# A chain of small matrix products: g and v passed on in two halves, and one add in four moved from VectorE to GpSimd

## The chip, the core and the metric

The kernel runs on one core of a Trainium2 chip. The metric is the device time of one launch in microseconds (us). The engines of the core are TensorE (PE in the profile; its weight loads stand apart as PEld), VectorE (DVE), ScalarE (ACT), GpSimd (POOL) and SyncE (SP, which issues the DMAs).

## The reference, cut to what matters

The input x has 512 images of 16 channels of 64x64, float32. Layer 0, in which the change lies, takes the logarithm of every symmetric 64x64 matrix, mixes the channels and takes the exponential; layers 1 to 3 are convolutions in the forms shown in the full reference.

```python
def reference(x, L0_conv_weights, ...):
    # layer 0
    g = _gn(x)                                   # group norm, 8 groups of 2 channels
    logs = _sym_matfunc(g, lambda w: jnp.log(jnp.maximum(w, EPS)))   # 512*16 matrices of 64x64
    mixed = jnp.einsum('ic,bcmn->bimn', sparsemax(L0_conv_weights), logs)
    x = x + _sym_matfunc(mixed, jnp.exp)
    # layers 1 to 3
    x = x + _L1_conv_ref(_gn(x), ...)
    x = x + _L2_conv_ref(_gn(x), ...)
    x = x + _L3_conv_ref(_gn(x), ...)
```

## The kernel before

`build` runs five parts one after the other: `group_statistics`, `spectral_log`, `mix_channels`, `spectral_exp` and `conv_layers`. Only `spectral_log` and its helper `crossed_product` are changed.

**What spectral_log does.** No eigenvectors are computed: 16 steps of a composite polynomial, with the coefficients of `Plan.LOG_STEPS`, give the logarithm through matrix products. With X the matrix that is worked on, one step k is

- Y = X·X (on PE into PSUM `ps`), g = Y + h·I (VectorE, L543, to SBUF `G`);
- g·g (PE into PSUM `pg`), v = g·g + d·I (VectorE, L547, to SBUF `V`);
- X·v (PE into `ps`), the next X = c·(X·v) (ScalarE, L515, to SBUF `X`);
- beside that a sum: S gets ± g (GpSimd, L392) and weight·g·g (VectorE, L553, read from `pg`).

In every fourth step (k % 4 == 3) X is also made symmetric: PE computes v·X into `pg` as well, ScalarE holds half of X·v (`XV`, L513), and VectorE adds the two halves into X (L560). PE may write v·X into `pg` only when L553 has read g·g there, so it waits for `v_summed`. At the end of a group the two partial sums `S[0]` and `S[1]` are joined (L567, L568, L398) with a piece turned by DMA, multiplied by X once more and stored.

**Tiling.** A lot is two images: a tile of 128 partitions by W = 1024 columns holds 32 matrices of 64x64, and fills two PSUM banks of 512 columns. A group is LOTS = 2 lots, worked on in turn, so there are 128 groups, in a loop on every engine. `crossed_product` is 64 matrix products of 64x64, four of them on different quarters of the array at a time; the j loop goes over the 8 columns blocks of each bank, so each value of j takes a 64-column block from both banks. It starts with a `pe.nop`, which carries the wait.

**Order.** The orders on the engines are written out by hand. In a step PE does: Y of lot 0, Y of lot 1, g·g of lot 0, g·g of lot 1, X·v of lot 0, X·v of lot 1 (L464 to L472), in a loop `pe.Fori` over four steps inside one over the four quarters of a group. VectorE does g of lots 0 and 1, v of lots 0 and 1, then the two sums L553. GpSimd does the two adds L392. The engines hand over by semaphores that count up: `product_ready`, `g_ready`, `v_ready`, `x_ready`, `g_summed`, `v_summed`, one of each for each lot. `G` and `V` have one buffer for each lot: g of step k+1 waits until GpSimd has added g of step k (`g_summed`).

Of the kernel before, what the change touches and what calls it, by code (L numbers as in the profile page):

```python
# [7 lines left out]
ALU = mybir.AluOpType  # L8
# [3 lines left out]
P = 128  # L12
# [4 lines left out]
LOT = 2  # L17
# [275 lines left out]
def spectral_log(nc, x, stats, logs):  # L293

    B = x.shape[0]
    GROUPS = B // (LOT * LOTS)
    STEPS = len(Plan.LOG_STEPS)  # L300
    LOG_EPS = math.log(LOG_FLOOR)
    SYM = 4
    rows, _, constant = square_plan()
    x_v, logs_v = lot_view(x), lot_view(logs)

    with ExitStack() as ctx:
        def sb(name, shape):
            return ctx.enter_context(nc.sbuf_tensor(name, shape, F32))
# [40 lines left out]
        stored = sems("log_stored")  # L349
        block = ctx.enter_context(nc.Block())  # L350

        CONSTS = 2
# [23 lines left out]
        @block.gpsimd  # L376
        def _(pool):
            build_identity(pool, ident, const_step, ident_ready)
            pool.wait_ge(ident_ready, 1)
            pool.tensor_scalar(half_constant[:, :], ident[:, :], 0.5 * constant, None, ALU.mult).then_inc(consts, 1)  # L380
            pool.tensor_scalar(floor[:, :], ident[:, :], LOG_EPS, None, ALU.mult).then_inc(consts, 1)  # L381
            for l in range(LOTS):
                pool.memset(credit[:, l:l + 1], 0.0).then_inc(stored[l], 1)
            pool.wait_ge(consts, CONSTS)

            def step(g, k):
                to = S[(k + 1) % 2]
                for l in range(LOTS):
                    pool.wait_ge(g_ready[l], g * STEPS + k + 1)
                    if k > 0:  # L390
                        pool.wait_ge(v_summed[l], g * STEPS + k)
                    pool.tensor_tensor(to[:, l, :], half_constant[:, :] if k == 0 else to[:, l, :], G[:, l, :],  # L392
                                       ALU.add if rows[k][3] else ALU.subtract).then_inc(g_summed[l], 1)

            def end(g):
# [57 lines left out]
        @block.tensor  # L453
        def _(pe):
            pe.wait_ge(ident_ready, 1)

            def transpose(g, l):
                pe.wait_ge(xs_ready[l], g + 1)
                lot_product(pe, ps[l], xs[:, l], ident).then_inc(product_ready[l], 1)

            def steps(g):
                with pe.Fori(0, STEPS // SYM) as q:
                    with pe.Fori(0, SYM) as j:
                        for l in range(LOTS):  # L464
                            pe.wait_ge(x_ready[l], g * XS + q * SYM + j + 1)
                            crossed_product(pe, ps[l], X[:, l], X[:, l]).then_inc(product_ready[l], 1)
                        for l in range(LOTS):
                            pe.wait_ge(g_ready[l], g * STEPS + q * SYM + j + 1)
                            crossed_product(pe, pg[l], G[:, l], G[:, l]).then_inc(product_ready[l], 1)
                        for l in range(LOTS):  # L470
                            pe.wait_ge(v_ready[l], g * STEPS + q * SYM + j + 1)
                            crossed_product(pe, ps[l], X[:, l], V[:, l]).then_inc(product_ready[l], 1)  # L472
                    for l in range(LOTS):
                        pe.wait_ge(v_summed[l], g * STEPS + q * SYM + SYM)
                        crossed_product(pe, pg[l], V[:, l], X[:, l]).then_inc(product_ready[l], 1)

            def end(g, more):
                if more:
                    for l in range(LOTS):
                        pe.wait_ge(x_ready[l], g * XS + XS)  # L480
                        transpose(g + 1, l)
                for l in range(LOTS):
                    pe.wait_ge(x_ready[l], g * XS + XS)
                    pe.wait_ge(l_ready[l], g + 1)
                    lot_product(pe, pg[l], X[:, l], V[:, l]).then_inc(product_ready[l], 1)

            for l in range(LOTS):
                transpose(0, l)
            with pe.Fori(0, GROUPS - 1) as g:
                steps(g)  # L490
                end(g, True)
            steps(GROUPS - 1)
            end(GROUPS - 1, False)

        @block.scalar
        def _(act):
# [12 lines left out]
            def step(g, k, more):  # L509
                for l in range(LOTS):  # L510
                    act.wait_ge(product_ready[l], count_xv(g, k))
                    if k % SYM == SYM - 1:
                        nc.scalar.mul(XV[:, l, :], ps[l][:, :], 0.5 * rows[k][2]).then_inc(xv_held[l], 1)  # L513
                    else:
                        nc.scalar.mul(X[:, l, :], ps[l][:, :], rows[k][2]).then_inc(x_ready[l], 1)  # L515
                if more:
                    a = k % 8 * 2
                    normalise(g + 1, k // 8, a, a + 2)
# [10 lines left out]
        def _(dve):  # L529
# [7 lines left out]
            def step(g, k):  # L537
                h, d, _, _, weight = rows[k]
                for l in range(LOTS):
                    dve.wait_ge(product_ready[l], count_y(g, k))  # L540
                    if k > 0:
                        dve.wait_ge(g_summed[l], g * STEPS + k)
                    nc.vector.scalar_tensor_tensor(G[:, l, :], ident[:, :], h, ps[l][:, :],  # L543
                                                   ALU.mult, ALU.add).then_inc(g_ready[l], 1)
                for l in range(LOTS):
                    dve.wait_ge(product_ready[l], count_gg(g, k))
                    nc.vector.scalar_tensor_tensor(V[:, l, :], ident[:, :], d, pg[l][:, :],  # L547
                                                   ALU.mult, ALU.add).then_inc(v_ready[l], 1)
                to = S[k % 2]
                for l in range(LOTS):  # L550
                    if k > 0:
                        dve.wait_ge(g_summed[l], g * STEPS + k)
                    nc.vector.scalar_tensor_tensor(to[:, l, :], pg[l][:, :], weight,  # L553
                                                   half_constant[:, :] if k == 0 else to[:, l, :],
                                                   ALU.mult, ALU.add).then_inc(v_summed[l], 1)
                if k % SYM == SYM - 1:
                    for l in range(LOTS):
                        dve.wait_ge(product_ready[l], count_vx(g, k))
                        dve.wait_ge(xv_held[l], g * (STEPS // SYM) + k // SYM + 1)
                        nc.vector.scalar_tensor_tensor(X[:, l, :], pg[l][:, :], 0.5 * rows[k][2], XV[:, l, :],  # L560
                                                       ALU.mult, ALU.add).then_inc(x_ready[l], 1)

            def end(g, more):
# [961 lines left out]
```

## Time and profile before

| | us |
|---|---|
| median of 3 runs | 27791.17 (27782.34 to 27796.05) |
| the profiled execution | 27786.92 |
| its span, first to last instruction | 27785.0 |
| VectorE busy in the span | 21803.4 (78%) |
| TensorE matmuls busy in the span | 23793.0 (86%) |
| GpSimd busy in the span | 12096.8 (44%) |
| `spectral_log` in the span, about | 340 to 19114 |

All times in the rows below are from the one profiled execution. "Busy" is the time in which an engine ran at least one instruction; waits, branches and semaphore instructions are not in it. PEld is the load of the stationary matrix of each product; a load overlaps the matmul before it.

### The profile page before, as it was taken

What the parts mean: (1) busy time and instruction counts of PE and PEld (TensorE: products, weight loads), DVE (VectorE), ACT (ScalarE), POOL (GpSimd) and SP (SyncE); (2) the same over time, 40 slices, a digit from 0 to 9 for tenths busy, and PEclk for the clock granted to TensorE, in tenths of its full rate; (3) what the DMA queues carried; (4) which work ended last, traced back from release to release, by engine and by line L of the source; (5) the groups of instructions that cost most, each with busy time, mean ns of one, the idle gap of its engine ahead of it and who ended that gap; (6) DMA issues with size and microseconds to landing.
All of it is one profiled execution on the core that took longest, in us unless ns stands there. A gap on an engine that the chain in (4) does not pass through costs nothing. (4 is left out here: it accounts for less than half of the span.)

```text
span 27785.0 us, 2162331 instructions
## 1 busy us (share of the span) xinstructions
PE 23793.0 (86%) x1020938; PEld 19134.4 (69%) x1020938; DVE 21803.4 (78%) x24054; ACT 8297.3 (30%) x12290; POOL 12096.8 (44%) x7491
## 2 busy tenths in 40 slices
PE   4888888888888888888888888887799989999998
PEld 3888888888888888888888888884588833333333
DVE  8888888888888888888888888884466655555555
ACT  1222223222222223222222223221233333333333
POOL 2555555555555555555555555551255510000000
PEclk9999999999999999999999999998999999999999
DMA  5000000000000000000000000005888722211221
GB/s 204 18 17 19 19 19 15 19 19 19 18 17 19 19 19 15 19 19 19 17 17 19 19 19 15 19 19 231 246 163 163 163 52 50 48 48 48 49 50 46
DMA packets 3411801, 1414.71 MB, mean 51 GB/s; under 512 B 3288544, under 2 KB 3288864, under 8 KB 3387168
## 3 DMA queue, kind: packets, MB, share of 16 engines
q1 hardware_dynamic: 3411744, 1413.99, 20.2%
q8 instruction: 32, 0.52, 0.0%
q14 instruction: 25, 0.20, 0.0%
HBM read 809.67 MB, written 536.90 MB: 48 GB/s over the span
## 5 line engine op out<-in xcount | busy, mean ns | idle before, releaser
L392 POOL TENSOR_TENSOR log_S<-log_S,log_G 128x1024 f32<-128x1024 f32 x3840 | 9039.8, 2376 | 6985.8 <-DVE log_G L543 6985.8
L515 ACT ACTIVATE log_X<-log_ps 128x1024 f32<-128x1024 f32 x3072 | 3147.8, 1025 | 10472.2 <-PE log_ps L115 10314.8
L115 PE MATMUL log_pg<-log_G 64*64 64x64 f32 x262144 | 4766.8, 223 | 1252.6 <-DVE log_G L543 1251.8
L543 DVE SCALAR_TENSOR_TENSOR log_G<-log_ident,log_ps 128x1024 f32<-128x1024 f32 x4096 | 4817.0, 1217 | 1046.7 <-PE log_ps L115 1046.7
L115 PEld LDWEIGHTS log_pg<-log_G 64*64 64x64 f32 x262144 | 4385.3, 137 | 1630.2 <-issue 1474.0
L547 DVE SCALAR_TENSOR_TENSOR log_V<-log_ident,log_pg 128x1024 f32<-128x1024 f32 x4096 | 4827.5, 1219 | 543.4 <-PE log_pg L115 543.4
L115 PE MATMUL log_ps<-log_V,log_X 64*64 64x64 f32 x262144 | 4736.8, 222 | 589.3 <-DVE log_V L547 586.7
L115 PEld LDWEIGHTS log_ps<-log_V,log_X 64*64 64x64 f32 x262144 | 4359.3, 136 | 960.4 <-issue 805.9
L115 PE MATMUL log_ps<-log_X 64*64 64x64 f32 x262144 | 4463.4, 221 | 612.9 <-ACT log_X L515 370.4
L115 PEld LDWEIGHTS log_ps<-log_X 64*64 64x64 f32 x262144 | 4199.1, 134 | 877.2 <-issue 831.6
L553 DVE SCALAR_TENSOR_TENSOR log_S<-log_pg,log_S 128x1024 f32<-128x1024 f32 x3840 | 4510.0, 1216 | 0.0
L1194 PE MATMUL net_ps<-net_PAD,net_main 128*128 128x512 f32 x6144 | 3016.5, 634 | 292.1 <-POOL net_PAD L1097 292.1
L1194 PEld LDWEIGHTS net_ps<-net_PAD,net_main 128*128 128x128 f32 x6144 | 1137.5, 196 | 1912.4 <-issue 1566.0
L1091 POOL COPY net_PAD<-net_PAD 128x16 f32<-128x16 f32 x512 | 109.8, 215 | 4903.7 <-ACT net_PAD L1240 4903.6
L513 ACT ACTIVATE log_XV<-log_ps 128x1024 f32<-128x1024 f32 x1024 | 1049.2, 1025 | 2611.4 <-PE log_ps L115 2557.0
L504 ACT ACTIVATE log_xs<-log_xin,log_stat 128x64 f32<-128x64 f32 x4096 | 1553.8, 429 | 13.4 <-POOL log_floor L381 13.4
L1202 PE MATMUL net_ps<-net_PAD,net_circ 32*32 32x512 f32 x12288 | 1454.0, 602 | 0.0
L560 DVE SCALAR_TENSOR_TENSOR log_X<-log_pg,log_XV 128x1024 f32<-128x1024 f32 x1024 | 1206.3, 1220 | 221.9 <-PE log_pg L115 221.9
L892 ACT ACTIVATE exp_E<-exp_ps 128x512 f32<-128x512 f32 x1536 | 834.2, 601 | 1651.3 <-PE exp_ps L151 1651.0
L1366 DVE TENSOR_TENSOR net_X<-net_ps,net_X 128x1024 f32<-128x1024 f32 x256 | 313.6, 1225 | 1232.6 <-PE net_ps L1194 1232.6
L151 PE MATMUL exp_ps<-exp_E 64*64 64x64 f32 x65536 | 1161.2, 221 | 68.4 <-issue 54.1
L151 PEld LDWEIGHTS exp_ps<-exp_E 64*64 64x64 f32 x65536 | 1101.5, 134 | 115.7 <-issue 110.0
(158 smaller groups left out, 20168.2 us busy)
## 6 DMA issues: line engine op xcount, KB each, us to landing
stat_X<-in_x SPq DMA_DIRECT2D x64, 2048.0 KB, 10.7
log_xin<-in_x SPq DMA_DIRECT2D x512, 256.0 KB, 3.2
logs<-log_F SPq DMA_DIRECT2D x512, 256.0 KB, 3.4
mix_src<-logs SPq DMA_DIRECT2D x64, 2048.0 KB, 12.9
mixed<-mix_dst SPq DMA_DIRECT2D x64, 2048.0 KB, 7.3
exp_M<-mixed SPq DMA_DIRECT2D x512, 256.0 KB, 4.5
exp_XR<-in_x SPq DMA_DIRECT2D x512, 256.0 KB, 4.1
x<-exp_OUT SPq DMA_DIRECT2D x512, 256.0 KB, 4.1
```

Source lines behind the costliest of these rows:

```text
L115: last = pe.matmul(psum[there, cols], lhsT[rows, cols], rhs[rows, cols], start=True, stop=True)
L151: last = pe.matmul(psum[there, out], lhsT[rows, cols], rhs[rows, cols], start=True, stop=True)
L392: pool.tensor_tensor(to[:, l, :], half_constant[:, :] if k == 0 else to[:, l, :], G[:, l, :], ALU.add if rows[k][3] else ALU.subtract).the ...
L504: ins = nc.scalar.activation(xs[:, l, cols], xin[:, l, cols], ACT.Identity, bias=stat[:, l, b, CG + j:CG + j + 1], scale=stat[:, l, b, j:j ...
L513: nc.scalar.mul(XV[:, l, :], ps[l][:, :], 0.5 * rows[k][2]).then_inc(xv_held[l], 1)
L515: nc.scalar.mul(X[:, l, :], ps[l][:, :], rows[k][2]).then_inc(x_ready[l], 1)
L543: nc.vector.scalar_tensor_tensor(G[:, l, :], ident[:, :], h, ps[l][:, :], ALU.mult, ALU.add).then_inc(g_ready[l], 1)
L547: nc.vector.scalar_tensor_tensor(V[:, l, :], ident[:, :], d, pg[l][:, :], ALU.mult, ALU.add).then_inc(v_ready[l], 1)
L553: nc.vector.scalar_tensor_tensor(to[:, l, :], pg[l][:, :], weight, half_constant[:, :] if k == 0 else to[:, l, :], ALU.mult, ALU.add).then ...
L560: nc.vector.scalar_tensor_tensor(X[:, l, :], pg[l][:, :], 0.5 * rows[k][2], XV[:, l, :], ALU.mult, ALU.add).then_inc(x_ready[l], 1)
L1194: last = pe.matmul(outs[r], main[r][:, j - 1, dx, :], pads[r][:, 1:1 + BLOCKS, dx:dx + N], start=(dx == 0), stop=(dx == TAPS - 1))
L1202: pe.matmul(outs[r][there], circ[rows, j - 1, dx, there], pads[r][rows, first:first + BLOCKS, dx:dx + N], start=False, stop=False)
```

## The change

`G` and `V` are still one buffer for each lot, but VectorE writes each in two instructions. Part 0 is the first 256 columns of each of the two banks (j = 0 to 3 of `crossed_product`), part 1 the other 256 of each. Each part counts `g_ready` or `v_ready` up by one, and PE waits before each half of the product. The products that wait for nothing new (Y and v·X) are issued in two halves as well, with a second `pe.nop`.

In step k % 4 == 1 for lot 0, and in step k % 4 == 2 for lot 1, the sum's weight·g·g is no longer read from PSUM by VectorE (L553). There v is scaled: V = weight·g·g + D with D = d·weight·I from SBUF, GpSimd adds the whole of V to S after its two adds of g, the constant that starts S (`half_constant`, now one for each lot) is lessened by what D brought in, and the factor with which ScalarE takes X·v is divided by weight (`factor`). The next v of that lot waits until GpSimd has read the old one.

```diff
+def halves_of(t, part):
+    return t.rearrange("p (b n) -> p b n", b=LOT)[:, :, part * BANK // 2:(part + 1) * BANK // 2]
-def crossed_product(pe, psum, lhsT, rhs):
+def crossed_product(pe, psum, lhsT, rhs, part):
     pe.nop(nofuse=True)
-    for j in range(CG):
+    for j in range(part * CG // 2, (part + 1) * CG // 2):
...
+    POOLED = (1, 2)
...
-        half_constant = sb("log_half_constant", [P, W])
+        half_constant = sb("log_half_constant", [P, LOTS, W])
+        D = sb("log_D", [P, LOTS, STEPS // SYM, W])
...
+        PARTS = 2
+        def pooled(l, k):
+            return k % SYM == POOLED[l]
+        def factor(l, k):
+            return rows[k][2] / (rows[k][4] if pooled(l, k) else 1.0)
...
                 for l in range(LOTS):
-                    pool.wait_ge(g_ready[l], g * STEPS + k + 1)
+                    pool.wait_ge(g_ready[l], PARTS * (g * STEPS + k + 1))
...
+                for l in range(LOTS):
+                    if pooled(l, k):
+                        pool.wait_ge(v_ready[l], PARTS * (g * STEPS + k + 1))
+                        pool.wait_ge(g_summed[l], g * STEPS + k)
+                        pool.tensor_tensor(S[k % 2][:, l, :], S[k % 2][:, l, :], V[:, l, :], ALU.add
+                                           ).then_inc(v_summed[l], 1)
...
                             pe.wait_ge(x_ready[l], g * XS + q * SYM + j + 1)
-                            crossed_product(pe, ps[l], X[:, l], X[:, l]).then_inc(product_ready[l], 1)
+                            crossed_product(pe, ps[l], X[:, l], X[:, l], 0)
+                            crossed_product(pe, ps[l], X[:, l], X[:, l], 1).then_inc(product_ready[l], 1)
                         for l in range(LOTS):
-                            pe.wait_ge(g_ready[l], g * STEPS + q * SYM + j + 1)
-                            crossed_product(pe, pg[l], G[:, l], G[:, l]).then_inc(product_ready[l], 1)
+                            pe.wait_ge(g_ready[l], PARTS * (g * STEPS + q * SYM + j) + 1)
+                            crossed_product(pe, pg[l], G[:, l], G[:, l], 0)
+                            pe.wait_ge(g_ready[l], PARTS * (g * STEPS + q * SYM + j) + 2)
+                            crossed_product(pe, pg[l], G[:, l], G[:, l], 1).then_inc(product_ready[l], 1)
...
-                    nc.vector.scalar_tensor_tensor(G[:, l, :], ident[:, :], h, ps[l][:, :],
-                                                   ALU.mult, ALU.add).then_inc(g_ready[l], 1)
+                    for part in range(PARTS):
+                        nc.vector.scalar_tensor_tensor(halves_of(G[:, l, :], part), halves_of(ident[:, :], part), h,
+                                                       halves_of(ps[l][:, :], part),
+                                                       ALU.mult, ALU.add).then_inc(g_ready[l], 1)
                 for l in range(LOTS):
                     dve.wait_ge(product_ready[l], count_gg(g, k))
-                    nc.vector.scalar_tensor_tensor(V[:, l, :], ident[:, :], d, pg[l][:, :],
-                                                   ALU.mult, ALU.add).then_inc(v_ready[l], 1)
+                    if k > 0 and pooled(l, k - 1):
+                        dve.wait_ge(v_summed[l], g * STEPS + k)
+                    for part in range(PARTS):
+                        to, base, square = (halves_of(a, part) for a in (
+                            V[:, l, :], D[:, l, k // SYM, :] if pooled(l, k) else ident[:, :], pg[l][:, :]))
...
                 to = S[k % 2]
                 for l in range(LOTS):
+                    if pooled(l, k):
+                        continue
```

X·v is split on PE as g·g is, with `v_ready`; v·X as Y is.

## Rows read from the trace of the kernel before

**Rows 1.** The page: the span, and busy time of engines (share, instructions).

```profile
span 27785.0 us, 2162331 instructions
PE 23793.0 (86%) x1020938; PEld 19134.4 (69%) x1020938; DVE 21803.4 (78%) x24054; ACT 8297.3 (30%) x12290; POOL 12096.8 (44%) x7491
```

**Rows 2.** Groups of spectral_log: line, form, xcount | busy us, mean ns | idle before, releaser.

```profile
L392 POOL TENSOR_TENSOR log_S<-log_S,log_G 128x1024 f32<-128x1024 f32 x3840 | 9039.8, 2376 | 6985.8 <-DVE log_G L543 6985.8
L515 ACT ACTIVATE log_X<-log_ps 128x1024 f32<-128x1024 f32 x3072 | 3147.8, 1025 | 10472.2 <-PE log_ps L115 10314.8
L543 DVE SCALAR_TENSOR_TENSOR log_G<-log_ident,log_ps 128x1024 f32<-128x1024 f32 x4096 | 4817.0, 1217 | 1046.7 <-PE log_ps L115 1046.7
L547 DVE SCALAR_TENSOR_TENSOR log_V<-log_ident,log_pg 128x1024 f32<-128x1024 f32 x4096 | 4827.5, 1219 | 543.4 <-PE log_pg L115 543.4
L560 DVE SCALAR_TENSOR_TENSOR log_X<-log_pg,log_XV 128x1024 f32<-128x1024 f32 x1024 | 1206.3, 1220 | 221.9 <-PE log_pg L115 221.9
```

**Rows 3.** Timeline of an ordinary step: start, length of the run, engine, xcount, idle before.

```profile
10012.65 2.35 DVE L543 SCALAR_TENSOR_TENSOR log_G<-log_ident,log_ps 128x1024 f32<-128x1024 f32 x2 [0.59 <-PE log_ps L115]
10013.95 4.70 POOL L392 TENSOR_TENSOR log_S<-log_S,log_G 128x1024 f32<-128x1024 f32 x2 [3.10 <-DVE log_G L543]
10013.98 2.18 PEld L115 LDWEIGHTS log_pg<-log_G 64*64 64x64 f32 x128 [0.64 <-issue]
10015.23 2.35 DVE L547 SCALAR_TENSOR_TENSOR log_V<-log_ident,log_pg 128x1024 f32<-128x1024 f32 x2 [0.24 <-PE log_pg L115]
10016.57 2.18 PEld L115 LDWEIGHTS log_ps<-log_V,log_X 64*64 64x64 f32 x128 [0.41 <-issue]
10017.50 2.35 DVE L553 SCALAR_TENSOR_TENSOR log_S<-log_pg,log_S 128x1024 f32<-128x1024 f32 x2
10017.82 2.15 ACT L515 ACTIVATE log_X<-log_ps 128x1024 f32<-128x1024 f32 x2 [4.99 <-PE log_ps L115]
10019.10 2.04 PEld L115 LDWEIGHTS log_ps<-log_X 64*64 64x64 f32 x128 [0.35 <-issue]
10020.44 2.35 DVE L543 SCALAR_TENSOR_TENSOR log_G<-log_ident,log_ps 128x1024 f32<-128x1024 f32 x2 [0.59 <-PE log_ps L115]
```

**Rows 4.** Timeline, PE's weight loads alone: X·v of lot 0, then of lot 1.

```profile
10016.57 1.05 PEld L115 LDWEIGHTS log_ps<-log_V,log_X 64*64 64x64 f32 x64 [0.41 <-issue]
...
10017.70 1.05 PEld L115 LDWEIGHTS log_ps<-log_V,log_X 64*64 64x64 f32 x64
```

**Rows 5.** Timeline of a step with k % 4 == 3, from its first g to the next.

```profile
10028.24 2.35 DVE L543 SCALAR_TENSOR_TENSOR log_G<-log_ident,log_ps 128x1024 f32<-128x1024 f32 x2 [0.60 <-PE log_ps L115]
...
10033.10 2.35 DVE L553 SCALAR_TENSOR_TENSOR log_S<-log_pg,log_S 128x1024 f32<-128x1024 f32 x2
...
10034.53 2.09 PEld L115 LDWEIGHTS log_pg<-log_X,log_V 64*64 64x64 f32 x128 [0.18 <-issue]
...
10035.86 2.36 DVE L560 SCALAR_TENSOR_TENSOR log_X<-log_pg,log_XV 128x1024 f32<-128x1024 f32 x2 [0.42 <-PE log_pg L115]
10037.20 2.19 PEld L115 LDWEIGHTS log_ps<-log_X 64*64 64x64 f32 x128 [0.59 <-issue]
...
10038.54 2.35 DVE L543 SCALAR_TENSOR_TENSOR log_G<-log_ident,log_ps 128x1024 f32<-128x1024 f32 x2 [0.32 <-PE log_ps L115]
```

**Rows 6.** Timeline in spectral_exp: 512-column VectorE instructions from PSUM, loads of a half product.

```profile
20407.31 0.68 DVE L904 SCALAR_TENSOR_TENSOR exp_R<-exp_ps,exp_R 128x512 f32<-128x512 f32 x1
20407.91 2.47 DVE L908 SCALAR_TENSOR_TENSOR exp_C<-exp_ps,exp_c 128x512 f32<-128x512 f32 x4
...
20406.91 0.59 PEld L151 LDWEIGHTS exp_ps<-exp_H,exp_U 64*64 64x64 f32 x32 [0.24 <-issue]
```

**Rows 7.** Timeline of a group's end and of the first step after it.

```profile
10107.34 2.84 DVE L568 TENSOR_TENSOR log_V<-log_S,log_ST 128x512 f32<-128x512 f32 x1
...
10115.93 2.34 DVE L543 SCALAR_TENSOR_TENSOR log_G<-log_ident,log_ps 128x1024 f32<-128x1024 f32 x2
...
10117.25 3.16 PEld L115 LDWEIGHTS log_pg<-log_G 64*64 64x64 f32 x128 [2.34 <-issue]
...
10124.74 2.35 DVE L543 SCALAR_TENSOR_TENSOR log_G<-log_ident,log_ps 128x1024 f32<-128x1024 f32 x2 [0.60 <-PE log_ps L115]
```

**Rows 8.** Stages: busy us (xcount) of PE, PEld, DVE, ACT, POOL, granted clock, DMA share, GB/s.

```profile
340.00:19114.00 18774.00, 16129.04 (x884898) 15000.14 (x884898) 16693.23 (x14364) 5556.89 (x8201) 10303.03 (x4367) 0.99 0.09 20
```

More of the change, by code:

```diff
@@ L379, in _ @@
             pool.wait_ge(ident_ready, 1)
-            pool.tensor_scalar(half_constant[:, :], ident[:, :], 0.5 * constant, None, ALU.mult).then_inc(consts, 1)
+            for l in range(LOTS):
+                share = sum(rows[k][1] * rows[k][4] for k in range(STEPS) if pooled(l, k))
+                pool.tensor_scalar(half_constant[:, l, :], ident[:, :], 0.5 * (constant - share), None, ALU.mult
+                                   ).then_inc(consts, 1)
+                for q in range(STEPS // SYM):
+                    _, d, _, _, weight = rows[q * SYM + POOLED[l]]
+                    pool.tensor_scalar(D[:, l, q, :], ident[:, :], d * weight, None, ALU.mult).then_inc(consts, 1)
             pool.tensor_scalar(floor[:, :], ident[:, :], LOG_EPS, None, ALU.mult).then_inc(consts, 1)
@@ L388, in step @@
                 for l in range(LOTS):
-                    pool.wait_ge(g_ready[l], g * STEPS + k + 1)
+                    pool.wait_ge(g_ready[l], PARTS * (g * STEPS + k + 1))
                     if k > 0:
                         pool.wait_ge(v_summed[l], g * STEPS + k)
-                    pool.tensor_tensor(to[:, l, :], half_constant[:, :] if k == 0 else to[:, l, :], G[:, l, :],
+                    pool.tensor_tensor(to[:, l, :], half_constant[:, l, :] if k == 0 else to[:, l, :], G[:, l, :],
                                        ALU.add if rows[k][3] else ALU.subtract).then_inc(g_summed[l], 1)
+                for l in range(LOTS):
+                    if pooled(l, k):
[3 more added lines that the diff above has]
+                                           ).then_inc(v_summed[l], 1)
             def end(g):
@@ L512, in step @@
                     if k % SYM == SYM - 1:
-                        nc.scalar.mul(XV[:, l, :], ps[l][:, :], 0.5 * rows[k][2]).then_inc(xv_held[l], 1)
+                        nc.scalar.mul(XV[:, l, :], ps[l][:, :], 0.5 * factor(l, k)).then_inc(xv_held[l], 1)
                     else:
-                        nc.scalar.mul(X[:, l, :], ps[l][:, :], rows[k][2]).then_inc(x_ready[l], 1)
+                        nc.scalar.mul(X[:, l, :], ps[l][:, :], factor(l, k)).then_inc(x_ready[l], 1)
                 if more:
@@ L542, in step @@
                         dve.wait_ge(g_summed[l], g * STEPS + k)
-                    nc.vector.scalar_tensor_tensor(G[:, l, :], ident[:, :], h, ps[l][:, :],
-                                                   ALU.mult, ALU.add).then_inc(g_ready[l], 1)
+                    for part in range(PARTS):
+                        nc.vector.scalar_tensor_tensor(halves_of(G[:, l, :], part), halves_of(ident[:, :], part), h,
+                                                       halves_of(ps[l][:, :], part),
+                                                       ALU.mult, ALU.add).then_inc(g_ready[l], 1)
                 for l in range(LOTS):
                     dve.wait_ge(product_ready[l], count_gg(g, k))
-                    nc.vector.scalar_tensor_tensor(V[:, l, :], ident[:, :], d, pg[l][:, :],
-                                                   ALU.mult, ALU.add).then_inc(v_ready[l], 1)
+                    if k > 0 and pooled(l, k - 1):
[4 more added lines that the diff above has]
+                        if pooled(l, k):
+                            nc.vector.scalar_tensor_tensor(to, square, weight, base,
+                                                           ALU.mult, ALU.add).then_inc(v_ready[l], 1)
+                        else:
+                            nc.vector.scalar_tensor_tensor(to, base, d, square,
+                                                           ALU.mult, ALU.add).then_inc(v_ready[l], 1)
                 to = S[k % 2]
                 for l in range(LOTS):
+                    if pooled(l, k):
+                        continue
                     if k > 0:
@@ L553, in step @@
                     nc.vector.scalar_tensor_tensor(to[:, l, :], pg[l][:, :], weight,
[L554 removed]
+                                                   half_constant[:, l, :] if k == 0 else to[:, l, :],
                                                    ALU.mult, ALU.add).then_inc(v_summed[l], 1)
@@ L559, in step @@
                         dve.wait_ge(xv_held[l], g * (STEPS // SYM) + k // SYM + 1)
-                        nc.vector.scalar_tensor_tensor(X[:, l, :], pg[l][:, :], 0.5 * rows[k][2], XV[:, l, :],
+                        nc.vector.scalar_tensor_tensor(X[:, l, :], pg[l][:, :], 0.5 * factor(l, k), XV[:, l, :],
                                                        ALU.mult, ALU.add).then_inc(x_ready[l], 1)
```

11 lines of the change are left out of this document (7 added, 4 removed).

## The prediction, made before the changed kernel was run

> **What bounds the kernel now.** I read the page first: VectorE is busy 78% of the span, PE's matmuls 86% [rows 1], so neither is plainly the limit. Then the stages: in the 18,774 us of spectral_log VectorE is busy 89% (16,693), GpSimd 55%, at a granted clock of 0.99, that is, the upper of PE's levels, 2.4 GHz [rows 8]. Then the timeline of one step, which repeats: from g to g 10012.65, 10020.44, 10028.24, a lap of 7.80 us [rows 3, 5]. The reader is to follow one lap in it. VectorE starts g of lot 0 at 0 (10012.65); PE's loads of g·g start at 1.33, when that instruction is over (1.22, [rows 2]) and 0.12 more; v starts at 2.58, 0.20 after the 64 loads of lot 0 (1.05, as in [rows 4]); both v's end at 4.93 (15.23 + 2.35). X·v of lot 1 starts 0.12 later, its loads last 1.05 [rows 4]; PE then needs 0.35 until Y of the next step (18.75 to 19.10), and from there to the next g it is 1.34 [rows 3]. Sum: 4.93 + 0.12 + 1.05 + 0.35 + 1.34 = 7.79. ScalarE's X is no later: it is there at 18.84 (17.82 + 1.02), and PE could start on it 0.12 later, at 18.96, but starts at 19.10. So the 0.35 is PE's own turn round its loop.
>
> So the lap is a chain of hand-overs, in which PE and VectorE wait for whole tiles of each other. VectorE is idle 0.59 + 0.24 a lap [rows 3]; the sums L553 (2.35) lie beside X·v, X and Y and set nothing.
>
> In a step with k % 4 == 3 the lap is 10.30 (10028.24 to 10038.54), and another chain sets it: v·X waits until L553 of lot 0 has read PSUM (33.10 + 1.22 = 34.32, loads at 34.53), then X (35.86), Y (37.20), g (38.54) [rows 5].
>
> **The halves.** Prices: a 512-column instruction of VectorE from two PSUM banks of 256 columns takes 0.68, and four in a row 2.47, so each starts 0.597 after the one before ((2.47 - 0.68) / 3) [rows 6]. A whole one is followed after 1.13 (2.35 - 1.22) [rows 2, 3]. A split therefore costs VectorE 2 × 0.597 - 1.13 = 0.06, four of them 0.25 a step. The 32 loads of a half product, started after a wait, last 0.59 [rows 6].
>
> An ordinary lap in the new order, from the first half of g of lot 0 at 0. VectorE's four halves of g start at 0, 0.60, 1.19, 1.79, and it is free at 2.39. PE starts the first half of g·g at 0.68 + 0.12 = 0.80, the second when the second half of g is there (0.597 + 0.68 + 0.12 = 1.40); it is done at 1.40 + 0.59 + 0.20 = 2.19. VectorE is still on g of lot 1 until 2.39, so v starts then and no earlier: of the 0.4 by which g·g comes earlier than 2.58, 0.2 is used. g·g of lot 1: second half at 1.79 + 0.68 + 0.12 = 2.59, done at 3.38, before VectorE wants it (3.58). So VectorE runs eight halves without a gap, and the last ends at 7 × 0.597 + 0.68 = 4.86, hardly before the 4.93 of now. What is gained comes behind it: only half a product is left to do, 0.59 for 1.05.
>
> New lap: 4.86 + 0.12 + 0.59 + 0.35 + 1.34 + 0.05 = 7.31; gain 0.49. The 0.05 is the second nop in Y, which no row shows. Between two products' loads lie at most 0.08, a wait in it (13.98 + 1.05 to 15.11 in a lap where PE waited for g of lot 1); so it is between 0 and 0.08. I take 0.05, as the nop has nothing to wait for but must still be passed. X of lot 0 is ready at 2.39 + 0.597 + 0.68 + 0.12 + 0.59 + 0.20 + 1.02 = 5.60, before PE's turn (5.57 + 0.35). VectorE's work in the lap is 8 × 0.597 + 2 × 1.13 = 7.04, so it is free 0.27 before the next g.
>
> The lap with k % 4 == 3: L553 of lot 0 starts after the eight halves, at 4.78, and ends at 6.00; v·X 6.12, X 1.33 + 0.05 later, Y 1.34 later, g 1.34 + 0.05 later: 10.23, gain 0.07. The halves do little where the whole sum is waited for.
>
> **The moved add.** It takes 1.13 from VectorE in two steps of four. In those laps VectorE would have been idle 0.27 anyway, and L553 of k % 4 == 1 and 2 releases nobody but GpSimd; so I cost it at nothing. The cover is that 0.27: were the chain shorter than 7.04, the two adds would be worth up to the difference. On GpSimd, adds follow each other after 2.33 (4.70 - 2.376 [rows 2, 3]). In a lap with three: g's adds start when both halves of g are there, at 1.36, the third ends at about 8.4. The next lap's first add wants to start at 7.31 + 1.36 = 8.67, so nothing queues up, in two such laps in a row too. The new wait of v on GpSimd is for step k+1 at 7.31 + 2.39 = 9.70, after 8.4; behind it on VectorE stand the rest of v and the sums, none held. Scaling v by weight changes operands (D for the identity), not the form of the instruction.
>
> GpSimd beside VectorE has a price in this kernel: L568, with two SBUF inputs, took 2.84 under GpSimd's add [rows 7]. The halves of g and v and L553 have one input from PSUM, and ran 1.22 beside GpSimd's adds [rows 2, 3]. I take no cost.
>
> **Against it from the skill.** What the rows show is that VectorE's next instruction starts 0.08 before the end of the last [rows 6]. The Trainium skill, "VectorE: DVE Perf Modes", section "The DRAIN you can't avoid", says that the next operation does not start until the pipeline is empty. By that rule every half would cost its full duration and the time would come out higher than before; it is the slower rival below. By the rows the sum stands as above.
>
> **Sum.** Ordinary laps: 3072 / 2 = 1536; laps with k % 4 == 3: 1024 / 2 = 512 [rows 2]. Gain 1536 × 0.49 + 512 × 0.07 = 789. Against the profiled execution: 27,786.9 - 789 = 26,998 (its span is 1.9 shorter). The median of the runs is 4 above it: 27,002. Of the 128 first laps of a group some are longer because PE is at the lower level, 1.2 GHz, after the end of a group (10115.93 to 10124.74, 128 loads in 3.16 for 2.18 [rows 3, 7]); their gain could be 0.49 less or more, ± 63 in all.
>
> **Rivals.**
>
> - PE's sequencer in the way: each half waits for a value of its own, worked out from three loop counters. PE's turn round the loop is 0.35 where a plain hand-over is 0.12, so such work can take 0.23. If one such piece a lap is not covered: gain 0.26, 1536 × 0.26 + 36 = 435, time 27,356. For it: the 0.35. Against: the waits for the first half find PE idle anyway, and the second half of g·g has 0.2 to spare.
> - The chain is shorter than I make it (Y's nop free, 0.1 of the turn covered since PE runs half a product): lap 7.17, gain 1536 × 0.63 + 36 = 1004, time 26,787. The floor is VectorE's 7.04 in the laps without a moved add.
> - Slower: halves don't overlap on VectorE, 0.68 from start to start. Then eight take 5.44; ordinary lap 5.44 + 0.12 + 0.59 + 0.35 + 1.39 = 7.89, longer by 0.09; with k % 4 == 3, L553 ends at 6.66, lap 10.89, longer by 0.59. 1536 × 0.09 + 512 × 0.59 = 440: time 28,231. It decides from a start to start of 0.65 on (four laps have 3 × 7 + 8 = 29 such distances on their chains; 29 × 0.053 eats the 1.54 gained in them). The four of [rows 6] speak against it; for it, that those write contiguous tiles and these every second run of 256 columns. The skill's rule named above is this rival.
> - No change: something takes the 6.2 a group back, such as PE at the lower level more often. One visit costs about 1 (3.16 for 2.18 in one pair of products [rows 3, 7]), so it would take six in a group. PE's waits grow shorter in the new lap, which speaks against it. Time 27,790.
>
> **Chances.** My sum 0.66, sequencer 0.14, shorter chain 0.08, halves that don't overlap 0.07, no change 0.05. Within 0.2% (56 us, about what a measurement of this kernel can tell from no change) only the last: faster 0.88, same 0.05, slower 0.07. My sum's own range is 26,890 to 27,130 (0.07 a lap for nop and turn, 63 for the first laps). The range for 8 in 10 reaches from the shorter chain to the sequencer: 26,780 to 27,350.
>
> **What would show it.** The halves of g and v: 8192 of each, 0.68 each, 0.60 apart; v 2.4 after g; no idle VectorE from g to the last v; loads of X·v in runs of 32, the last run 0.12 after VectorE; laps of 7.31 and 10.23; GpSimd busy some 2,400 longer (1024 adds of 2.376), its adds as long as before; VectorE idle before g about 0.3 in laps without a moved add, and 1.4 with one. I am wrong if v waits for g·g, if PE starts a half much later than 0.12 after its wait, if halves of VectorE lie more than 0.6 apart, or if laps with a moved add are shorter than those without.

## The result and the profile after

The changed kernel takes 26,705.4 us (median of four runs, 26,700.6 to 26,709.4), the kernel before 27,791.7 (27,782.3 to 27,796.1): a ratio of 0.9609, interval 0.9593 to 0.9626. It is faster, as forecast, but by 1,086 us instead of 789, and the time lies 75 below the range's low end. The profiled execution took 26,702.6.

The page's span and busy times, and the groups that answer to [rows 1] and [rows 2]:

```profile
span 26700.7 us, 2182820 instructions
...
PE 24324.1 (91%) x1020938; PEld 20147.5 (75%) x1020938; DVE 20970.2 (79%) x31222; ACT 8295.4 (31%) x12290; POOL 14490.3 (54%) x8524
...
L416 POOL TENSOR_TENSOR log_S<-log_S,log_G 128x1024 f32<-128x1024 f32 x3840 | 9027.0, 2372 | 3509.5 <-DVE log_G L580 3394.3
...
L580 DVE SCALAR_TENSOR_TENSOR log_G<-log_ident,log_ps 128x512 f32<-128x512 f32 x8192 | 5077.3, 682 | 1349.1 <-PE log_ps L121 1329.6
...
L594 DVE SCALAR_TENSOR_TENSOR log_V<-log_ident,log_pg 128x512 f32<-128x512 f32 x6144 | 3835.6, 678 | 1.8 <-PE log_pg L121 1.8
...
L422 POOL TENSOR_TENSOR log_S<-log_S,log_V 128x1024 f32<-128x1024 f32 x1024 | 2430.2, 2373 | 0.0
```

The halves of g take 0.682 and those of v 0.678; v, before which VectorE was idle 543 us [rows 2], is waited for no more (1.8). GpSimd's new adds (L422) take 2,430, its old ones as long as before. The stage spectral_log, to be set against [rows 8]; columns as there:

```profile
340.00:18027.00 17687.00, 16645.64 (x884907) 16005.98 (x884907) 15862.17 (x21532) 5557.38 (x8202) 12700.20 (x5400) 1.00 0.09 22
```

The granted clock is 1.00 where it was 0.99; both are PE's upper level. From its first instruction to its last, its start included, the stage takes 18,643.8 before (343.0 to 18,986.9 in the timeline) and 17,542.3 after (343.2 to 17,885.5), 1,101.5 less. The rest of the program is 17 longer (27,785.0 − 18,643.8 = 9,141.2; 26,700.7 − 17,542.3 = 9,158.4).

Timeline of an ordinary step of after, k % 4 == 1, with a moved add in lot 0; columns as in [rows 3]:

```profile
9999.74 2.48 DVE L580 SCALAR_TENSOR_TENSOR log_G<-log_ident,log_ps 128x512 f32<-128x512 f32 x4
...
10000.54 2.38 PEld L121 LDWEIGHTS log_pg<-log_G 64*64 64x64 f32 x128
...
10002.13 1.28 DVE L591 SCALAR_TENSOR_TENSOR log_V<-log_pg,log_D 128x512 f32<-128x512 f32 x2
...
10003.33 1.27 DVE L594 SCALAR_TENSOR_TENSOR log_V<-log_ident,log_pg 128x512 f32<-128x512 f32 x2
...
10004.31 1.03 ACT L551 ACTIVATE log_X<-log_ps 128x1024 f32<-128x1024 f32 x1 [4.29 <-PE log_ps L121]
...
10004.52 1.21 DVE L602 SCALAR_TENSOR_TENSOR log_S<-log_pg,log_S 128x1024 f32<-128x1024 f32 x1
...
10005.55 2.14 PEld L121 LDWEIGHTS log_ps<-log_X 64*64 64x64 f32 x128 [0.25 <-issue]
...
10005.75 2.37 POOL L422 TENSOR_TENSOR log_S<-log_S,log_V 128x1024 f32<-128x1024 f32 x1
...
10006.89 2.48 DVE L580 SCALAR_TENSOR_TENSOR log_G<-log_ident,log_ps 128x512 f32<-128x512 f32 x4 [1.15 <-PE log_ps L121]
```

And PE's loads in the same step, the second half of X·v of lot 1:

```profile
10004.72 0.59 PEld L121 LDWEIGHTS log_ps<-log_V,log_X 64*64 64x64 f32 x32
```

The reader is to see VectorE without a gap from 9999.74 to 10004.60 (v starts at 2.39; the last half ends at 4.86), the last 32 loads 0.12 behind it, over at 10005.31, Y only 0.24 after that, and g 1.34 after Y: a lap of 7.15 (10006.89 − 9999.74). VectorE is idle 1.15 before the next g, since it does one sum (L602) where it did two.

The step with k % 4 == 3, which answers to [rows 5], and the g of the step after the next one:

```profile
10014.05 2.48 DVE L580 SCALAR_TENSOR_TENSOR log_G<-log_ident,log_ps 128x512 f32<-128x512 f32 x4 [1.16 <-PE log_ps L121]
...
10018.84 2.35 DVE L602 SCALAR_TENSOR_TENSOR log_S<-log_pg,log_S 128x1024 f32<-128x1024 f32 x2
...
10020.17 2.19 PEld L121 LDWEIGHTS log_pg<-log_X,log_V 64*64 64x64 f32 x128 [0.55 <-issue]
...
10021.51 2.36 DVE L609 SCALAR_TENSOR_TENSOR log_X<-log_pg,log_XV 128x1024 f32<-128x1024 f32 x2 [0.32 <-PE log_pg L121]
...
10022.89 2.15 PEld L121 LDWEIGHTS log_ps<-log_X 64*64 64x64 f32 x128 [0.53 <-issue]
...
10024.23 2.48 DVE L580 SCALAR_TENSOR_TENSOR log_G<-log_ident,log_ps 128x512 f32<-128x512 f32 x4 [0.36 <-PE log_ps L121]
...
10031.38 2.48 DVE L580 SCALAR_TENSOR_TENSOR log_G<-log_ident,log_ps 128x512 f32<-128x512 f32 x4
```

This lap is 10.18; the lap behind it (10024.23 to 10031.38), which has no moved add, is 7.15, just like the one that has.

The first step of a group, against [rows 7]:

```profile
9960.87 2.47 DVE L580 SCALAR_TENSOR_TENSOR log_G<-log_ident,log_ps 128x512 f32<-128x512 f32 x4
9961.67 2.38 PEld L121 LDWEIGHTS log_pg<-log_G 64*64 64x64 f32 x128 [1.80 <-issue]
...
9968.08 2.48 DVE L580 SCALAR_TENSOR_TENSOR log_G<-log_ident,log_ps 128x512 f32<-128x512 f32 x4
```

A lap of 7.21, where it was 8.81; the 128 loads take the 2.38 of any other step. The lower clock, 1.2 GHz, is granted in the first lap of 79 groups of 127 before and of one after (269.6 us of spectral_log in all, then 3.4). Before, those 79 laps took 8.75 on average and the other 48 took 7.82; the 126 after at the upper clock took 7.20.

Mean laps over all 128 groups, before and after: ordinary 7.80 and 7.16 (1,408 laps: 897 us saved); first of a group 8.41 and 7.24 (128: 150); k % 4 == 3 inside a group 10.32 and 10.17 (384: 56); the last with the group's end 20.30 and 20.12 (127: 23). Against that, the first g of the stage is at 392.3 instead of 367.7, since GpSimd builds nine more constants ahead of it. Eight of them are D, in two runs of four; timeline of GpSimd at the stage's start:

```profile
349.70 11.31 POOL L404 TENSOR_SCALAR log_D<-log_ident 128x1024 f32<-128x1024 f32 x4
...
363.94 11.31 POOL L404 TENSOR_SCALAR log_D<-log_ident 128x1024 f32<-128x1024 f32 x4
```

Together 897 + 150 + 56 + 23 − 25 = 1,101, the stage's 1,101.5; less the 17 of the rest, the 1,084 by which the spans differ.

### The profile page after: what moved, and what is told of

It reads as the page before. It is cut to its first block and busy times, and to the rows that moved or that the text cites. A ratio compares the mean times of both kernels' runs of the same rounds, so it can differ in the third digit from the quotient of the medians.

```text
span 26700.7 us, 2182820 instructions
## 1 busy us (share of the span) xinstructions
PE 24324.1 (91%) x1020938; PEld 20147.5 (75%) x1020938; DVE 20970.2 (79%) x31222; ACT 8295.4 (31%) x12290; POOL 14490.3 (54%) x8524
## 5 line engine op out<-in xcount | busy, mean ns | idle before, releaser
L580 DVE SCALAR_TENSOR_TENSOR log_G<-log_ident,log_ps 128x512 f32<-128x512 f32 x8192 | 5077.3, 682 | 1349.1 <-PE log_ps L121 1329.6
L121 PE MATMUL log_pg<-log_G 64*64 64x64 f32 x262144 | 5093.8, 223 | 216.5 <-DVE log_G L580 215.2
L121 PE MATMUL log_ps<-log_V,log_X 64*64 64x64 f32 x262144 | 5094.0, 223 | 2.6 <-issue 2.6
L121 PEld LDWEIGHTS log_pg<-log_G 64*64 64x64 f32 x262144 | 4806.5, 134 | 313.1 <-issue 230.3
L121 PEld LDWEIGHTS log_ps<-log_V,log_X 64*64 64x64 f32 x262144 | 4806.0, 134 | 93.0 <-issue 2.9
L594 DVE SCALAR_TENSOR_TENSOR log_V<-log_ident,log_pg 128x512 f32<-128x512 f32 x6144 | 3835.6, 678 | 1.8 <-PE log_pg L121 1.8
L602 DVE SCALAR_TENSOR_TENSOR log_S<-log_pg,log_S 128x1024 f32<-128x1024 f32 x2816 | 3342.1, 1212 | 0.0
L422 POOL TENSOR_TENSOR log_S<-log_S,log_V 128x1024 f32<-128x1024 f32 x1024 | 2430.2, 2373 | 0.0
L121 PE MATMUL log_pg<-log_X,log_V 64*64 64x64 f32 x65536 | 1173.9, 221 | 225.0 <-DVE log_S L602 225.0
L121 PEld LDWEIGHTS log_pg<-log_X,log_V 64*64 64x64 f32 x65536 | 1078.6, 134 | 320.2 <-issue 280.3
```

The source lines that it names most:

```text
L422: pool.tensor_tensor(S[k % 2][:, l, :], S[k % 2][:, l, :], V[:, l, :], ALU.add).then_inc(v_summed[l], 1)
L580: nc.vector.scalar_tensor_tensor(halves_of(G[:, l, :], part), halves_of(ident[:, :], part), h, halves_of(ps[l][:, :], part), ALU.mult, ALU ...
L594: nc.vector.scalar_tensor_tensor(to, base, d, square, ALU.mult, ALU.add).then_inc(v_ready[l], 1)
```

## The experiments

The theory after the result: the lap is the predicted chain, with two terms too large (PE's turn, Y's nop), and the halves do everything; the moved add brings nothing and costs its constants at the start. Rivals: the moved add is what shortens the laps or keeps PE at its upper clock; one pair of halves alone does it.

**Halves without the moved add.** No square is moved, and the eight constants that scale v (D) are not built.

```diff
 def pooled(l, k):
-    return k % SYM == POOLED[l]
+    return False
```

> The changed kernel without the moved add: g and v in halves as there, but VectorE does L553's sum for both lots in every step, and the tiles D are not built. Theory (an ordinary lap is the chain of eight VectorE halves, half a product, PE's turn and Y, 7.16 us; VectorE's own work in a lap, 8 x 0.597 + 2 x 1.13 = 7.04, lies under it): the laps stay at 7.16 with and without a sum moved, VectorE is idle only about 0.1 before g in each of them; GpSimd starts some 25 us earlier because it builds ten constants less (2.8 us each). Time 26,680, within 25. Rival (VectorE's load sets the lap, the moved add is a good part of the gain): laps of k % 4 == 1 and 2 grow by 0.3 or more, 1024 of them: 27,010 or later.

Measured: 26,686.1, ratio 0.9601 (0.9585 to 0.9617), some 19 less than with both parts. Its timeline, two g's and the sums between:

```profile
10005.06 2.48 DVE L576 SCALAR_TENSOR_TENSOR log_G<-log_ident,log_ps 128x512 f32<-128x512 f32 x4 [0.36 <-PE log_ps L121]
...
10009.85 2.35 DVE L598 SCALAR_TENSOR_TENSOR log_S<-log_pg,log_S 128x1024 f32<-128x1024 f32 x2
...
10012.22 2.48 DVE L576 SCALAR_TENSOR_TENSOR log_G<-log_ident,log_ps 128x512 f32<-128x512 f32 x4
```

The lap is 7.16 with both sums on VectorE. The first g is at 369.7, not 392.3. So the moved add shortens no lap, and the constants cost 23 us before the stage can begin.

**The moved add without halves.**

```diff
-for part in range(PARTS):
-    nc.vector.scalar_tensor_tensor(halves_of(G[:, l, :], part), ...)
+nc.vector.scalar_tensor_tensor(G[:, l, :], ident[:, :], h, ps[l][:, :], ...)
...
-    pe.wait_ge(g_ready[l], PARTS * (g * STEPS + q * SYM + j) + 1)
-    crossed_product(pe, pg[l], G[:, l], G[:, l], 0)
-    pe.wait_ge(g_ready[l], PARTS * (g * STEPS + q * SYM + j) + 2)
-    crossed_product(pe, pg[l], G[:, l], G[:, l], 1).then_inc(product_ready[l], 1)
+    pe.wait_ge(g_ready[l], g * STEPS + q * SYM + j + 1)
+    crossed_product(pe, pg[l], G[:, l], G[:, l]).then_inc(product_ready[l], 1)
```

and the same for v.

> The changed kernel with g and v in one piece each and whole products on PE, only the moved add kept. Theory (L553 lies beside X.v, X and Y and sets nothing): laps of 7.80 and 10.30 as before the change, some 25 us more at the start for the constants: 27,815, within 25 of it. Rival (the add relieves VectorE where it is needed): 0.2 or more off the laps with a moved add, 1024 x 0.2: 27,610 or less.

Measured: 27,824.4, ratio 1.0011 (1.0001 to 1.0021). Laps stay at 7.80 and 10.32; 80 of 127 groups have a first lap at the lower clock, where 79 had before. Alone, the moved add costs about 30 us. The rival that credits it is out.

**Halves of v alone** (g whole, as in the diff above) and then **halves of g alone** (v whole).

> The changed kernel with g in one piece (one VectorE instruction, one wait on PE), v in halves, the moved add kept. Theory: v starts 2.58 after g as before the change, its last half ends at 2.58 + 3 x 0.597 + 0.68 = 5.05; then 0.12 + 0.59 + 0.24 + 1.34: lap 7.34, 0.18 over the changed kernel; laps with k % 4 == 3 0.19 over it. 26,705 + 1536 x 0.18 + 512 x 0.19 = 27,079. If PE is at its lower level again at the start of groups, up to 90 more. Rival (the halves of g carry the gain, those of v only give back what VectorE pays for them): lap near 7.8.

> The changed kernel with v in one piece, g in halves, the moved add kept. Theory: v starts at 2.39, both v's end at 2.39 + 1.13 + 1.22 = 4.74; then 0.12, a whole product 1.05, PE's turn 0.35 as before the change, 1.34: lap 7.60, 0.44 over the changed kernel; with k % 4 == 3 about as there. 26,705 + 1536 x 0.44 = 27,380. Here PE's turn should be 0.35 again and not 0.24, since it follows a whole product. Rival as in the run with v in halves: lap near 7.16.

Measured: 27,197.7 (0.9786, 0.9770 to 0.9802) and 27,427.4 (0.9869, 0.9853 to 0.9885). Timeline with v in halves, from X·v's loads:

```profile
9999.96 1.19 PEld L121 LDWEIGHTS log_ps<-log_V,log_X 64*64 64x64 f32 x64
...
10001.39 2.14 PEld L121 LDWEIGHTS log_ps<-log_X 64*64 64x64 f32 x128 [0.25 <-issue]
...
10002.73 2.35 DVE L578 SCALAR_TENSOR_TENSOR log_G<-log_ident,log_ps 128x1024 f32<-128x1024 f32 x2 [1.16 <-PE log_ps L121]
```

And with g in halves:

```profile
10000.40 2.48 DVE L579 SCALAR_TENSOR_TENSOR log_G<-log_ident,log_ps 128x512 f32<-128x512 f32 x4 [0.63 <-PE log_ps L121]
...
10004.13 2.18 PEld L121 LDWEIGHTS log_ps<-log_V,log_X 64*64 64x64 f32 x128 [0.55 <-issue]
...
10006.66 2.04 PEld L121 LDWEIGHTS log_ps<-log_X 64*64 64x64 f32 x128 [0.34 <-issue]
...
10008.00 2.48 DVE L579 SCALAR_TENSOR_TENSOR log_G<-log_ident,log_ps 128x512 f32<-128x512 f32 x4 [1.72 <-PE log_ps L121]
```

Ordinary laps of 7.36 and 7.60 (medians) were measured, 7.34 and 7.60 expected: v's halves save 0.44, g's 0.20, together 0.64. In laps with k % 4 == 3 the halves of g alone do best: 10.10, against 10.37 with v's alone and 10.17 with both. With v in halves PE's turn is 0.25, with v whole 0.34, near the 0.35 of [rows 3]. In both kernels PE still issues X·v as two half products; with v whole the second has no wait of its own, and its 32 loads follow the first 32 at once. So the turn depends on whether the last 32 loads come after a wait of their own. Both kernels took more than expected: 119 and 47. In spectral_log itself they lie 426 and 653 above the changed kernel (expected 374 and 675); the convolution stage, which no edit touches, is 73 and 66 longer, and in it PE was at the lower clock for 582 and 568 us instead of 506 to 516. Why is open. The laps hold the argument.

**Why the turn is shorter.** PE's sequencer works ahead of its loads. Sequencer rows of before, around the end of the inner loop (duration in ns, then first and last time):

```profile
L463 PEldq ALU_OP  x1: 36/36/36, 10018.5 to 10018.5; - x1
...
L463 PEldq COMPARE_BRANCH  x1: 208/208/208, 10018.6 to 10018.6; - x1
...
L463 PEldq FUSED_REGOPS  x1: 153/153/153, 10018.8 to 10018.8; - x1
```

And of after:

```profile
L493 PEldq ALU_OP  x1: 32/32/32, 10004.9 to 10004.9; - x1
...
L493 PEldq COMPARE_BRANCH  x1: 207/207/207, 10005.0 to 10005.0; - x1
...
L493 PEldq FUSED_REGOPS  x1: 147/147/147, 10005.3 to 10005.3; - x1
```

From the loop's first register operation to Y it is 0.65 both times (10018.45 to 10019.10, 10004.91 to 10005.55). Before, it begins 0.30 ahead of the end of the loads (18.75); now 0.40 ahead (10005.31). The medians over all laps but those with k % 4 == 3 are the same. More of the same work lies under the loads, so 0.24 of it stays visible for 0.35. What lets the sequencer come to it earlier behind a wait for 32 loads than behind one for 64 is not shown. Four kernels try this from both sides: the loop taken away, and work put into it at two places.

**Inner loop written out, in after and in before.**

```diff
-with pe.Fori(0, SYM) as j:
+for j in range(SYM):
```

> The changed kernel with PE's inner loop over four steps written out, so that no branch and no loop counter lies between X.v of one step and Y of the next; all else as it is. Theory (Y waits for PE's own turn round its loop, not for X): X of lot 0 is there 5.60 after g, Y can start at 5.72 for 5.81 now: lap 7.07 for 7.16, just above VectorE's own 7.04. 1536 x 0.09 = 138: 26,567, spectral_log 17,405 for 17,542. Rival (Y waits for X, or the longer code has to be fetched): 26,705 or more.

> The kernel before the change with PE's inner loop over four steps written out, nothing else. Theory: Y starts 0.12 after X, at 18.96 for 19.10 in the lap shown: lap 7.66 for 7.80; 1536 x 0.14 = 215: 27,576, spectral_log 18,430 for 18,644. Rival (the 0.35 between the last loads of X.v and Y is not the loop): no change, 27,791.

Measured: 38,528 (1.3863) and 37,680 (1.3555). The pages' rows of the queue that brings in instructions (packets, MB, share), for after, and then for the two kernels, which have the same row:

```profile
q8 instruction: 32, 0.52, 0.0%
```

```profile
q8 instruction: 7952, 130.29, 1.6%
```

And the timeline of the first of the two, loads only:

```profile
10001.52 1.15 PEld L121 LDWEIGHTS log_ps<-log_V,log_X 64*64 64x64 f32 x69 [1.46 <-issue]
...
10005.81 1.15 PEld L121 LDWEIGHTS log_pg<-log_X,log_V 64*64 64x64 f32 x71 [2.32 <-issue]
```

Against their own counterparts with the loop, these are 44% and 36% more. The loop written out is fetched again and again, and PE stops in the middle of a product: the last 69 of 128 loads come after 1.46 us of nothing, the last 71 of the next 128 after 2.32. In spectral_log PE was also at the lower clock for 6,240 and 4,570 us; what share of the loss that is, no run separates. The expected gains of some 140 and 220 us are not seen, and the question of a lap without the turn is not answered by it.

**Two nops at the top of the loop, or inside Y.** Both add two instructions of PE without a wait or a result, ahead of the wait for X of lot 0, or between the halves of its Y:

```diff
 for l in range(LOTS):
+    if l == 0:                        # first kernel
+        pe.nop(nofuse=True); pe.nop(nofuse=True)
     pe.wait_ge(x_ready[l], g * XS + q * SYM + j + 1)
     crossed_product(pe, ps[l], X[:, l], X[:, l], 0)
+    if l == 0:                        # second kernel
+        pe.nop(nofuse=True); pe.nop(nofuse=True)
     crossed_product(pe, ps[l], X[:, l], X[:, l], 1).then_inc(product_ready[l], 1)
```

> The changed kernel with two empty nops of PE more in each step, before its wait for X of lot 0. Theory (Y of lot 0 is held by PE's own turn round its loop, about 0.65 from the last product it has issued, and X is there before): each nop is paid in full, 0.05 to 0.1 each, in all 2048 laps but a little less in those with k % 4 == 3: 26,705 + 200 to 400. Rival (Y waits for X): X is later than the turn, so up to 0.1 is hidden, 26,705 to 26,760.

> The changed kernel with the same two nops in another place: between the two halves of Y of lot 0, where PE has 64 products of 64x64 queued up. Theory (a nop that has nothing to wait for is free while PE's queue is ahead; so was the second nop in Y, for which the forecast took 0.05): 26,705 within 25. Rival (each nop costs its 0.05 to 0.1 wherever it stands): 26,705 + 200 to 400, as at the top.

Measured: 26,855.6 (0.9663, 0.9647 to 0.9680) and 26,711.4 (0.9612, 0.9596 to 0.9628). At the top they cost 150 us, less than the 200 to 400 expected, since a nop is only about 0.04. But they are paid in full: ordinary laps 7.240 for 7.164, those with k % 4 == 3 10.27 for 10.17 (1,408 × 0.076 + 384 × 0.094 = 143). Timeline of that kernel:

```profile
10003.35 2.38 PEld L121 LDWEIGHTS log_ps<-log_V,log_X 64*64 64x64 f32 x128
...
10006.06 2.07 PEld L121 LDWEIGHTS log_ps<-log_X 64*64 64x64 f32 x128 [0.32 <-issue]
...
10007.40 2.48 DVE L583 SCALAR_TENSOR_TENSOR log_G<-log_ident,log_ps 128x512 f32<-128x512 f32 x4
```

The turn has grown from 0.25 to 0.32. Inside Y the same two nops leave the laps at 7.16 to 7.17: there they are hidden behind loads that PE has queued. So the turn still sets when Y starts, and Y's second nop is free.

**The moved add in another place.** If the halves leave only the laps with k % 4 == 3 on the chain through L602, the sum to move is that of k % 4 == 3, for both lots, except in the last step. Then v·X need not wait for it. In the first of two kernels PE's last quarter of a group is written out, so that only it has the wait; in the second the loop stays, and VectorE counts that semaphore up by two in the step before.

```diff
-POOLED = (1, 2)
+POOLED = (3, 3)
 def pooled(l, k):
-    return k % SYM == POOLED[l]
+    return k % SYM == POOLED[l] and k < STEPS - 1
...                                     # first kernel, PE
+    if last:
+        pe.wait_ge(v_summed[l], g * STEPS + STEPS)
...
+with pe.Fori(0, STEPS // SYM - 1) as q:
+    quarter(g, q, False)
+quarter(g, STEPS // SYM - 1, True)
...                                     # second kernel, VectorE's sum L602
-    ALU.mult, ALU.add).then_inc(v_summed[l], 1)
+    ALU.mult, ALU.add).then_inc(v_summed[l], 2 if pooled(l, k + 1) else 1)
```

> The changed kernel with the moved adds put elsewhere: in steps k % 4 == 3 (but the last of a group) for both lots, none in the others; v.X then needs no wait for a sum, since nobody reads PSUM after v; PE's last quarter of a group stands apart to keep its wait. Theory (the wait for L553 is what holds the lap with k % 4 == 3): v.X starts some 0.1 after the loads of X.v, at 5.65 after g for 6.12 now, and X, Y and g as much earlier: lap 9.70 for 10.17, 384 of them: 26,705 - 180 = 26,525; the other laps stay at 7.16 although VectorE does all the sums in them. GpSimd does four adds in such a lap, until 10.7, in time for the next g sum at 9.70 + 1.36. Rival 1 (the wait was hidden behind the other half of X): 26,705. Rival 2 (four adds a lap are too many for GpSimd, v of the next step waits for them): 26,705 or later.

> The moved adds of both lots in steps k % 4 == 3 (but the last of a group) as in the run that did so with PE's last quarter written out, now with PE's code as short as in the changed kernel: the wait before v.X stays in the loop, and VectorE counts v_summed up by two in the step before, so that the wait is over in advance where nobody reads PSUM after v. GpSimd's added sum counts g_summed. Theory (what the other run lost, it lost to PE fetching code; its laps with k % 4 == 3 inside the loop were 9.48): 9.48 for 10.17 in 384 laps, the others 7.16 to 7.20: 26,705 - 265 = 26,440, spectral_log 17,275 for 17,542; instruction packets in queue q8 32 as in the changed kernel. Rival (the loss there came from the moved adds themselves, four of GpSimd in one lap): over 26,705, with long laps where GpSimd is late.

Measured: 27,846 (1.0018, 1.0009 to 1.0028) and 26,514.0 (0.9542, 0.9526 to 0.9558). The first kernel's laps with k % 4 == 3 were 9.47, shorter than the 9.70 expected, but first laps of 11.3 and last ones of 24.4 took that back. Its instruction queue's row on the page points to the reason; besides, the first lap of every group but the first is at the lower clock:

```profile
q8 instruction: 1552, 25.43, 0.4%
```

The second has 32 packets again. Timeline of a step with k % 4 == 3 in the first, from its g to v·X:

```profile
10042.57 2.48 DVE L585 SCALAR_TENSOR_TENSOR log_G<-log_ident,log_ps 128x512 f32<-128x512 f32 x4
...
10048.02 1.99 PEld L121 LDWEIGHTS log_pg<-log_X,log_V 64*64 64x64 f32 x128
```

The same in the second, up to the next g, and a row of PE's sequencer at the wait before v·X (L514):

```profile
10013.15 2.48 DVE L585 SCALAR_TENSOR_TENSOR log_G<-log_ident,log_ps 128x512 f32<-128x512 f32 x4
...
10018.83 1.99 PEld L121 LDWEIGHTS log_pg<-log_X,log_V 64*64 64x64 f32 x128
...
10022.86 2.48 DVE L585 SCALAR_TENSOR_TENSOR log_G<-log_ident,log_ps 128x512 f32<-128x512 f32 x4 [0.32 <-PE log_ps L121]
```

```profile
L514 PEldq FUSED_REGOPS  x1: 108/108/108, 10018.6 to 10018.6; - x1
```

v·X starts 5.68 after g, where it was 6.12, and the lap is 9.71 for 10.18 (mean 9.69). That is worth 191 us against the changed kernel, 185 of them in these 384 laps and the rest by two constants fewer at the start: the same sum, moved in a step where VectorE's work on it is on the chain. But laps of 9.48 and a time of 26,440 were expected, 74 us less. In the first kernel v·X starts 5.45 after g, with no wait and no gap behind X·v. In the second, whose wait is over in advance, PE's sequencer still has to work out the value waited for, and does so only when the loads of X·v are nearly over (18.59, loads until 18.73). So the wait costs 0.22 a lap (9.69 − 9.47), 84 us in 384 laps.

**The constants built by VectorE.** The kernel just shown, with the constant and D written by VectorE instead of GpSimd, and ScalarE no longer waiting for them.

```diff
-pool.tensor_scalar(D[:, l, q, :], ident[:, :], d * weight, None, ALU.mult).then_inc(consts, 1)
+nc.vector.tensor_scalar(D[:, l, q, :], ident[:, :], d * weight, None, ALU.mult).then_inc(consts, 1)
...
-    act.wait_ge(consts, CONSTS)
```

> The run with the moved adds in steps k % 4 == 3 and short PE code, and besides: the constants half_constant and D are built by VectorE, which has nothing to do there until the first matrices are scaled, and ScalarE doesn't wait for constants. Theory: the first g comes some 20 to 25 us earlier than with eight constants of 2.8 us on GpSimd: 26,415. Rival (the start is set by the loads): 26,440.

Measured: 26,491.5 (0.9533, 0.9517 to 0.9548), 22.5 less than the kernel above; 25 were expected. The first g comes at 363.7 instead of 386.6. This is the fastest version of the study, 214 us below the changed kernel.

## Why the prediction was off

- **VectorE's halves: right.** 0.68 each, four in 2.48, v at 2.39, the last half over at 4.86, forecast to 0.01. The Trainium skill, "VectorE: DVE Perf Modes", section "The DRAIN you can't avoid", has the next operation start only when the pipeline is empty. The same paragraph adds that one that is not held starts earlier, which the prediction left out when it took the rule against its sum. The trace agrees with that addition: halves of 0.68 start 0.6 apart. The rival of halves that don't overlap is out.
- **The hand-over to X·v and its 32 loads: right**, 0.12 and 0.59; so is 1.34 from Y to g.
- **PE's turn, the step that failed.** I carried 0.35 over as a constant. It is the visible rest of 0.65 of sequencer work that begins while the last loads still run, and it measured 0.24 to 0.25 in the changed kernel and with v alone in halves, 0.34 to 0.35 before and with g alone in halves. **Y's second nop** was put at 0.05 and is free, as two extra ones are. The lap is thus 4.86 + 0.12 + 0.59 + 0.24 + 1.34 = 7.15, the rival "the chain is shorter" (7.17), to which I gave 0.08. These two terms are 0.147 × 1,408 = about 207 of the 295 us by which the saving was too small. Even that rival's time, 26,787, is 82 above the measured one; the other points say where that comes from.
- **The first laps of groups** were given the gain of any other, ± 63; they gained 1.17, 87 us more. Some 71 of these are the clock (79 laps of 8.75 instead of 7.82, then one); the others are the two terms above. The lower clock is nearly gone from these laps with the halves: 79 groups before, 80 with the moved add alone; 1 in the changed kernel, 1 with the halves alone, 8 with v's, none with g's. That the halves do it is shown; by which of PE's shorter waits is not. The prediction had the clock in its range, but put its part in the sum at nothing.
- **Laps with k % 4 == 3**: the predicted chain, 4.79, 6.12 and so on, without the nops' two 0.05, but with Y 0.04 later behind X: 10.18 for 10.23. As the mean lap before was 10.32 and not 10.30, 0.15 was gained each instead of 0.07. With the last laps, about 43 us more.
- **The moved add: worth nothing in the laps, as forecast**, and GpSimd is never late. But the step "I cost it at nothing" left out the nine constants it adds: 2.85 us apart on GpSimd (two runs of four start 14.24 apart, with one more between), ahead of the first g, together 25 us. With the 17 of the rest of the program: 207 + 87 + 43 − 25 − 17 = 295, all of the difference.
- PE's sequencer in the way, by a wait with a computed value in each half: no sign of it in the changed kernel, where PE's loads start 0.12 after VectorE's halves. The mechanism exists, though: at the end of the inner loop, such a wait cost 0.22 in the kernel with the adds in k % 4 == 3.

Open: why the convolution stage was some 70 us longer with halves of v or of g alone; why the sequencer comes to its work earlier behind a half product; how short a lap would be without PE's turn. At most 0.09 is left there, as X of lot 0 is there at 10005.34 (10004.31 + 1.03) and could be used 0.12 later, at 10005.46, where Y starts at 10005.55.

## What to carry to other kernels

The gap at the end of PE's loop was here the rest of work that the sequencer does under the last loads, so it changed when those changed; look where that work begins, and don't carry the gap over as a constant. When work is moved to a freer engine, move it in the step whose chain waits for it: the add was worth nothing in steps k % 4 == 1 and 2 and some 185 us in k % 4 == 3. Count what a change needs once at the start, and count the size of a loop's code before writing it out.

## What the runs showed of the hardware

- PE's code: writing out a loop body of one step four times raised the fetched instructions from 0.52 to 130.29 MB and the time by 44% (after) and 36% (before); one more copy of the loop per group (25.43 MB) cost 5% against the same idea in the loop.
- A nop on PE cost 0.04 us at the top of a loop, and nothing between the halves of a product. A wait that was over in advance, but whose value had to be computed, cost 0.22 at a loop's end.
- The lower clock in the first lap of 79 of 127 groups, worth some 71 us, came down to one group with the same products in laps of 7.16 us instead of 7.80; to 8 with halves of v alone (7.36), to none with halves of g alone (7.60).
